# A fused attention and FP4 feed-forward kernel: the gate-times-up tile stored in pairs, its weights loaded from two queues, and each engine's steps in another order

## The chip, the cores and the metric

The kernel runs on one core of a Trainium2 chip. The metric is the device time of one execution in microseconds (us), lower is better. A core has five engines with a queue of instructions each: TensorE (PE, matrix products), VectorE (DVE), ScalarE (ACT), GpSimd (POOL) and SyncE (SP, which here only issues transfers). They meet through semaphores.

## The reference

For 16 batches of 512 rows of 512 features, in f32 (cut to what matters):

```python
x = x + tanh(g_xattn) * xattn(layernorm(x), ctx, ctx, fside, mask, wq, wk, wv, wo)   # 16 heads, 120 keys
x = x + tanh(g_ffn) * ffn(layernorm(x), w_gate, w_up, w_down)

def fp4_quant_dequant(x):                 # blocks of 16 neighbours along the last dimension
    scale = max(max(abs(block)) / 6, 1e-12)
    q = nearest_of_grid(abs(x / scale)) * sign(x) * scale
def fp4_linear(x, w):
    return fp4_quant_dequant(x) @ fp4_quant_dequant(w).T
def ffn(x):                               # 512 -> 1408 -> 512
    h = silu(fp4_linear(x, w_gate)) * fp4_linear(x, w_up)
    return fp4_linear(h, w_down)
```

## The kernel before

**Tiles and steps.** The 8192 rows are 64 tiles of 128 rows, four to a batch (`c` is 0 to 3). Everything is unrolled into steps T = -4 to 65. In one step each engine works on several tiles in different stages: T+4 is loaded and normalised, T+3 gets its queries and scores, T+2 its softmax, T+1 the attention's output, the second normalisation and its quantisation, T the gate and up products (six chunks, `f1(0)` to `f1(5)`, then `silu(c)` on ACT and `mult(c)` on DVE), and T-1 the quantisation of the product `h` (`h_scales`, `h_values`, `h_row`, `h_rounding`, `h_to_grid`, `h_products`), its transpose by a transfer (`hidden_t`) and the down product (`down`). `output()` in step T adds the down product of T-2 to the residual rows. So a step costs what its slowest engine, or the chain between engines, needs. Once in four steps keys are projected (`c` = 0), once values (`c` = 2); in `c` = 1 SP copies the keys' twelve pieces; in `c` = 3 the next batch's context is turned.

**What sets the order.** Each engine has a list of calls, written by hand, one for the steps from 0 on and one for -4 to -1. An engine takes its list strictly in order; a wait holds back all that stands behind it.

**The tile h.** `h` is 128 x 1408 f32, a tile's hidden row of 88 blocks of 16. The weight columns of gate and up are put so that element j of block b lies at position j*88+b. `h_scales` takes the maximum over each block and so reads single words 352 bytes apart (L317). The other passes over `h` read it in the order in which it lies. `hsp` holds two f16 parts of each block's scale (made by POOL, `scale_parts`), `hhl` the quantised rows in two f16 parts.

**The first steps.** Before step 0 all weights are loaded, scaled and split in two f16 parts; gate, up and down weights are quantised too. They go through sixteen jobs in the slots `weights(0)` to `weights(3)` of steps -4 to -1: DVE rounds, PE transposes, ACT takes the result out of PSUM (`down_out`, `pair_out`). All loads are issued by SP.

**ScalarE's tables.** `exps(u)` (four heads' exponentials each, u = 0 to 3) and `silu(c)` need different function tables; a load stands wherever one follows the other.

## Time and profile before

| | |
|---|---|
| median of 3 runs | 2253.48 us (2250.82 to 2256.4) |
| the profiled execution's own time | 2251.02 us |
| its span, first to last instruction | 2249.2 us |
| PE busy | 1999.8 us, 89% |
| DVE busy | 2077.5 us, 92% |
| ACT busy | 1279.4 us, 57% |
| POOL busy | 1389.9 us, 62% |
| granted TensorE clock, mean | 0.973 |

The profiled execution spent 1.8 us outside its span. Two engines are busy for about nine tenths of it. `output()` runs once in a step, 64 times in all, so the distance between two of them is the length of a step.

### The profile page before, as it was taken

How to read it: one execution, taken by the hardware profiler on the slowest of the kernel's cores; microseconds unless marked ns; L12 is line 12 of the kernel's file. 1: busy time of each engine (PE TensorE's matmuls, PEld its weight loads, DVE VectorE, ACT ScalarE, POOL GpSimd, SP SyncE). 2: the span in 40 equal slices, each digit the busy share in tenths (PEclk: the TensorE clock that was granted, in tenths of full speed). 3: DMA queues.
4: the chain of work that ended last, by engine and by line, in shares of the span. 5: the costliest groups of instructions: out<-in, count | busy, mean ns of one | idle time of the engine just before them, and what ended most of it. 6: DMA issues, size and time to landing. Idle time of an engine off the chain costs nothing.

```text
span 2249.2 us, 47873 instructions
## 1 busy us (share of the span) xinstructions
PE 1999.8 (89%) x16200; PEld 1136.9 (51%) x16200; DVE 2077.5 (92%) x4858; ACT 1279.4 (57%) x3430; POOL 1389.9 (62%) x1505
## 2 busy tenths in 40 slices
PE   0245899999999999999999999999999999999995
PEld 0234555555555555555555555555555555555442
DVE  6988899999999999999999999999999999999984
ACT  2456656665566555665566656565656656566520
POOL 2333576676766667666766667666676666766621
PEclk9956999999999999999999999999999999999997
DMA  7012445555555545555555545556454555545531
GB/s 254 14 33 50 88 101 96 110 111 101 99 102 106 118 89 103 104 111 102 101 101 105 120 94 102 100 111 115 95 110 90 117 110 101 101 98 105 99 64 35
DMA packets 700933, 222.98 MB, mean 99 GB/s; under 512 B 676752, under 2 KB 676752, under 8 KB 700688
## 3 DMA queue, kind: packets, MB, share of 16 engines
q1 hardware_dynamic: 700688, 219.93, 49.0%
q8 instruction: 128, 2.10, 0.4%
q14 instruction: 117, 0.96, 0.1%
HBM read 41.95 MB, written 16.78 MB: 26 GB/s over the span
## 4 chain that ended last, share of the span: by engine, by line
PE 46%; DVE 21%; SPq 12%; issue 6%; DMA 5%; POOL 2%; ACT 1%; DVEq 0%; POOLq 0%; ACTq 0%
PE ps_d L1262 7%; PE ps_d L1264 7%; PE ps_d L1263 7%; SPq L498 6%; PE ps_f L1262 6%; PE ps_f L1263 6%; PE ps_f L1264 6%; DMA ha<-hhl 5%; SPq L512 5%; DVE hsc L317 4%; PE ps_s L1357 2%; DVE h L325 1%; DVE h L1068 1%; DVE hhl L346 1%; DVE xn L1107 1%
## 5 line engine op out<-in xcount | busy, mean ns | idle before, releaser
L1262 PE MATMUL ps_f<-WGU,xqT 128*128 128x512 f16 (+1 forms) x1536 | 557.2, 363 | 36.1 <-DVE h L1068 35.8
L1263 PE MATMUL ps_f<-WGU,xqT 128*128 128x512 f16 (+1 forms) x1536 | 556.0, 362 | 0.0
L1264 PE MATMUL ps_f<-WGU,xqT 128*128 128x512 f16 (+1 forms) x1536 | 555.9, 362 | 0.0
L737 ACT ACTIVATE sg<-ps_f,un 128x256 f32<-128x256 f32 (+1 forms) x384 | 174.5, 454 | 594.8 <-PE ps_f L1264 594.0
L595 POOL TENSOR_TENSOR se<-se,gp 128x480 f32<-128x480 f32 x256 | 353.7, 1382 | 212.5 <-ACT se L769 212.5
L769 ACT ACTIVATE se<-se,nmax 128x120 f32<-128x120 f32 x1024 | 389.9, 382 | 64.1 <-DVE nmax L1089 63.1
L599 POOL TENSOR_TENSOR se<-se,rden 128x480 f32<-128x480 f32 x256 | 253.6, 991 | 234.6 <-DVE rden L1119 224.3
L1262 PE MATMUL ps_d<-WD,ha 128*128 128x512 f16 x704 | 268.2, 381 | 33.7 <-DMA ha<-hhl 33.6
L1263 PE MATMUL ps_d<-WD,ha 128*128 128x512 f16 x704 | 267.4, 380 | 0.0
L1264 PE MATMUL ps_d<-WD,ha 128*128 128x512 f16 x704 | 267.3, 380 | 0.0
L1262 PEld LDWEIGHTS ps_f<-WGU,xqT 128*128 128x128 f16 x1536 | 150.2, 98 | 195.3 <-DVE h L1068 52.3
L619 POOL TENSOR_TENSOR xin<-xin,boB 128x512 f32<-128x512 f32 x64 | 160.9, 2514 | 134.2 <-DVE xn L1107 134.2
L1089 DVE CUSTOM_DVE_ANT_0 se<-ps_s,neg 128x120 f32<-128x120 f32 x1024 | 223.7, 277 | 16.1 <-PE ps_s L1357 15.1
L317 DVE TENSOR_REDUCE hsc<-h 128x88 f32<-128x1408 f32 x64 | 231.8, 3621 | 2.2
L1264 PEld LDWEIGHTS ps_f<-WGU,xqT 128*128 128x128 f16 x1536 | 150.5, 98 | 154.8 <-issue 1.4
L1263 PEld LDWEIGHTS ps_f<-WGU,xqT 128*128 128x128 f16 x1536 | 150.6, 98 | 136.3 <-issue 1.1
L769 ACT ACTIVATION_READ_ACCUMULATOR se<-se,nmax 128x1 f32 x1024 | 191.6, 187 | 0.0
L1068 DVE SCALAR_TENSOR_TENSOR h<-ps_f,un,sg 128x256 f32<-128x256 f32 (+1 forms) x384 | 174.1, 453 | 13.2 <-ACT sg L737 13.1
L1262 PE MATMUL ps_p<-xTh,Wq 128*128 128x128 f16 x1024 | 180.0, 222 | 0.8 <-DVE xTl L1212 0.8
L1263 PE MATMUL ps_p<-xTl,Wq 128*128 128x128 f16 x1024 | 179.9, 222 | 0.0
L1264 PE MATMUL ps_p<-xTh,Wq 128*128 128x128 f16 x1024 | 179.7, 222 | 0.0
L642 POOL TENSOR_TENSOR qlo<-p,qhi 128x512 f16<-128x512 f32 x64 | 150.4, 2350 | 12.9 <-ACT qhi L817 10.8
(177 smaller groups left out, 4588.0 us busy)
## 6 DMA issues: line engine op xcount, KB each, us to landing
xin<-in_x SPq DMA_DIRECT2D x64, 256.0 KB, 3.0
qs<-qhi SPq DMA_DIRECT2D x512, 32.0 KB, 1.9
out_rows<-x SPq DMA_DIRECT2D x64, 256.0 KB, 2.7
qs<-qlo SPq DMA_DIRECT2D x256, 32.0 KB, 1.9
cx<-in_ctx SPq DMA_DIRECT2D x16, 240.0 KB, 3.5
mraw<-in_mask_BxSxS_ik SPq DMA_DIRECT2D x64, 60.0 KB, 2.6
gp<-in_fside_BxSxS SPq DMA_DIRECT2D x64, 60.0 KB, 2.8
ks<-khi SPq DMA_DIRECT2D x128, 30.0 KB, 1.9
```

The lines of the kernel that those rows point to most:

```text
L317: done(nc.vector.tensor_reduce(amax, amax_view, AX.X, ALU.max, apply_absolute_value=True))
L595: pool.tensor_tensor(e, e, gp[:, r, :].unsqueeze(1).to_broadcast([P, 4, SK]), ALU.mult)\
L599: pool.tensor_tensor(e, e, rden[:, r, 4 * u:4 * u + 4].unsqueeze(2) .to_broadcast([P, 4, SK]), ALU.mult).then_inc(pr_ok, 1)
L619: pool.tensor_tensor(xin[:, X.ring(4), :], xin[:, X.ring(4), :], boB[:, :], ALU.add)\
L642: pool.tensor_tensor(qlo[:, :, :], p32[:, :].rearrange("p (m r) -> p m r", r=P), qhi[:, :, :], ALU.subtract).then_inc(q_low, 1)
L737: act.activation(sg[:, c % 2, 0:w], ps_f[c % 2][:, 0:w], ACT.Silu, scale=un[:, 4:5])\
L769: last = act.activation(e, e, ACT.Exp, bias=nmax[:, r, i:i + 1], scale=-1.0, accum_out=den[:, r, i:i + 1])
L1068: vec.scalar_tensor_tensor(dst, ps_f[c % 2][:, w:2 * w].rearrange("p (j b) -> p j b", j=BLOCK), un[:, 5:6], sg[:, c % 2, 0:w].rearrange("p ...
L1089: last = vec.tensor_tensor_reduce(se[:, j * SK:(j + 1) * SK], ps_s[u % 2][:, i * SK:(i + 1) * SK], neg[:, r, :], -1.0, 3.4e38, ALU.add, AL ...
L1262: mm(out_, a[0], b[0], start=first, stop=False)
L1263: mm(out_, a[0], b[1], start=False, stop=False)
L1264: return mm(out_, a[1], b[0], start=False, stop=last)
```

## The change

`h` is now stored with pairs inside: element (j, e) of block b at position (j*88+b)*2+e, j = 0 to 7, e = 0 or 1. ScalarE makes this order when it takes the transposed gate and up rows out of PSUM (`pair_out`); the down weights get the same order in `down_halves`. What reads or multiplies `h` by block follows: the maximum is taken over both j and e, the inverse scales are written twice side by side (`twice`) by one more DVE instruction, `hsp` is twice as long. `hrow` has two buffers. `w_up` and the small inputs are issued from ACT's queue. In the last two steps DVE quantises first and adds afterwards, and SP turns before it stores. All lists of calls are new.

```diff
-        hsp = sb("hsp", [P, 2, HB], F16)
-        hrow = sb("hrow", [P, 4])
+        hsp = sb("hsp", [P, 2, 2 * HB], F16)
+        hrow = sb("hrow", [P, 2, 4])
...
+            twice = sc[:, 4:6, :].rearrange("p i b -> p (i b)")
...
-                done(nc.vector.tensor_reduce(amax, amax_view, AX.X, ALU.max, apply_absolute_value=True))
+                done(nc.vector.tensor_reduce(amax, amax_view, AX.X if run == 1 else AX.XY, ALU.max,
+                                             apply_absolute_value=True))
...
-                done(nc.vector.scalar_tensor_tensor(v3, src, TIE, over(inv), ALU.mult, ALU.mult))
+                if run == 1:
+                    done(nc.vector.scalar_tensor_tensor(v3, src, TIE, over(inv), ALU.mult, ALU.mult))
+                else:
+                    done(nc.vector.tensor_scalar(twice.rearrange("p (b e) -> p b e", e=run),
+                                                 inv.unsqueeze(2).to_broadcast([P, nb, run]), TIE, None, ALU.mult))
+                    after()
+                    done(nc.vector.tensor_tensor(v3, v3, over(twice), ALU.mult))
...
-                ve, hq_step, HQ_N, L, hq_abs, h_part, h3, h[:, r, :].rearrange("p (j b) -> p b j", j=BLOCK),
+                ve, hq_step, HQ_N, L, hq_abs, h_part, None, h[:, r, :].rearrange("p (j b e) -> p b j e", j=BLOCK // 2, e=2),
...
+        def down_halves(r, y):
+            inv = d_inv[:, r * HB:(r + 1) * HB].unsqueeze(1).unsqueeze(3).to_broadcast([P, BLOCK // 4, HB, 2])
+            dst = y.rearrange("p (t j b e) -> p t j b e", t=2, j=BLOCK // 4, e=2)
+            src = wd32[:, r, :].rearrange("p (b t e j) -> p t j b e", t=2, j=BLOCK // 4, e=2)
+            return [(dst[:, t, :, :, :], src[:, t, :, :, :], inv) for t in range(2)]
...
-                pool.tensor_tensor(sp[:, 0, :], c9, d9, ALU.subtract).then_inc(parted, 1)
+                pool.tensor_tensor(part(0), wide(c9), wide(d9), ALU.subtract).then_inc(parted, 1)
...
-                pool.tensor_tensor(sp[:, 1, :], sf, sp[:, 0, :], ALU.subtract).then_inc(parted, 1)
+                pool.tensor_tensor(part(1), wide(sf), part(0), ALU.subtract).then_inc(parted, 1)
...
+            for c in range(NCH):
+                load_gu(ac, 1, w_up, c)
...
-                    act.activation(dst[:, :, lo:lo + P], g_banks[t], ACT.Copy).then_inc(wt_out, 1)
+                    run = n * P // 2
+                    for z in range(0, P, run):
+                        last = act.activation(
+                            dst[:, :, lo + z:lo + z + run].rearrange("p m (a e) -> p m a e", e=2),
+                            g_banks[t][:, :, z:z + run].rearrange("p m (e a) -> p m a e", e=2), ACT.Copy)
+                    last.then_inc(wt_out, 1)
...
-                    exps(0); weights(0); exps(1); weights(1); exps(2); exps(3); attention_hi(); queries()
+                    weights(0); exps(0); exps(1); queries(); weights(1); attention_hi(); hidden_magnitude()
...
-                    loads(); side(); store(); keys(); queries(); hidden_t(); probs_t(0); probs_t(1)
+                    loads(); keys(); store(); queries(); side(); hidden_t(); probs_t(0); probs_t(1)
...
+                if T.begun() and not steps_of(T):
+                    hidden_scales(); h_values(); h_row(); h_rounding(); h_to_grid(); h_products(); output()
```

DVE, the head of one step with `c` = 3, before: L1188 is `output()`, L317 the maximum over the blocks of `h`, L325 the values, L1068 `mult(0)` and `mult(1)`, L1206 `middle()` (the attention's rows added).

```order
L1188 SCALAR_TENSOR_TENSOR x<-ps_d,hrow,x 128x512
L317 TENSOR_REDUCE hsc<-h 128x88
...
L323 RECIPROCAL hsc<-hsc 128x88
L325 SCALAR_TENSOR_TENSOR h<-h,hsc 128x1408
...
L1068 SCALAR_TENSOR_TENSOR h<-ps_f,un,sg 128x16x16
L1206 SCALAR_TENSOR_TENSOR x<-ps_d,un,xin 128x512
L337 SCALAR_TENSOR_TENSOR h<-ha,h 128x1408
L1068 SCALAR_TENSOR_TENSOR h<-ps_f,un,sg 128x16x16
L341 SCALAR_TENSOR_TENSOR hhl<-ha,h 128x1408
L1107 TENSOR_SCALAR xn<-xin,mv,rstd 128x512
L346 TENSOR_TENSOR hhl<-hhl,hsp 128x2816
```

And the same place now: L320 is the maximum, L332 the added instruction, L335 the values, L1115 `mult`, L1252 `middle()`.

```order
L1234 SCALAR_TENSOR_TENSOR x<-ps_d,hrow,x 128x512
L320 TENSOR_REDUCE hsc<-h 128x88
...
L327 RECIPROCAL hsc<-hsc 128x88
L332 TENSOR_SCALAR hsc<-hsc 128x176
L335 TENSOR_TENSOR h<-h,hsc 128x1408
...
L347 SCALAR_TENSOR_TENSOR h<-ha,h 128x1408
L1115 SCALAR_TENSOR_TENSOR h<-ps_f,un,sg 128x8x32 x2
L351 SCALAR_TENSOR_TENSOR hhl<-ha,h 128x1408
L1252 SCALAR_TENSOR_TENSOR x<-ps_d,un,xin 128x512
L356 TENSOR_TENSOR hhl<-hhl,hsp 128x2816
L1154 TENSOR_SCALAR xn<-xin,mv,rstd 128x512
```

`mult(0)` moved behind the first rounding pass, and `middle()` behind the second; what stands between `output()` and the third `mult` is the same set of work, with one instruction more.

ACT, a step with `c` = 3, before: `exps` is L769, the queries L814 and L817, the magnitude of `h` L669, `silu` L737, the softmax's high part L748.

```order
L769 ACT_TABLE_LOAD
L769 ACTIVATE se,den<-se,nmax 128x120 x16
L784 ACTIVATE aTh<-ps_a 128x512
L814 ACTIVATE p<-ps_p,bcol,un 128x128 x4
L817 ACTIVATE qhi<-p 128x512
L737 ACT_TABLE_LOAD
L737 ACTIVATE sg<-ps_f,un 128x256
L669 ACTIVATE ha<-h 128x1408
L737 ACTIVATE sg<-ps_f,un 128x256
L748 ACTIVATE ph<-se 128x8x120
L737 ACTIVATE sg<-ps_f,un 128x256 x2
```

And now, with `exps` at L811 and `silu` at L779:

```order
L811 ACT_TABLE_LOAD
L811 ACTIVATE se,den<-se,nmax 128x120 x8
L856 ACTIVATE p<-ps_p,bcol,un 128x128 x4
L859 ACTIVATE qhi<-p 128x512
L826 ACTIVATE aTh<-ps_a 128x512
L697 ACTIVATE ha<-h 128x1408
L779 ACT_TABLE_LOAD
L779 ACTIVATE sg<-ps_f,un 128x256 x2
L811 ACT_TABLE_LOAD
L811 ACTIVATE se,den<-se,nmax 128x120 x4
L790 ACTIVATE ph<-se 128x8x120
L811 ACTIVATE se,den<-se,nmax 128x120 x4
```

The exponentials are split: half stand at the head, half behind `silu(1)`, and a table load stands at each turn. The next two rows after these are `L779 ACT_TABLE_LOAD` and `silu(2)`, `silu(3)`. Four loads stand in a step where there were two, 248 in the program where there were 124.

SP, the head of a step with `c` = 1, before: loads of `xin`, mask and factors (L406, L416, L417), the store (L485), the keys' pieces (L512), the queries' pieces (L498), the transpose of `hhl` (L434).

```order
L406 DMA xin<-in_x 128x512
L416 DMA mraw<-in_mask_BxSxS_ik 128x120
L417 DMA gp<-in_fside_BxSxS_0 128x120
L485 DMA out_rows<-x 128x512
L512 DMA ks<-khi 32x4x120 x8
L512 DMA ks<-klo 32x4x120 x4
L498 DMA qs<-qhi 32x4x128 x4
L498 DMA qs<-qlo 32x4x128 x4
L498 DMA qs<-qhi 32x4x128 x4
L434 DMA_TRANSPOSE ha<-hhl 128x22x128
```

And now, where L529 are the keys, L499 is the store, L515 the queries and L448 the transpose:

```order
L420 DMA xin<-in_x 128x512
L529 DMA ks<-khi 32x4x120 x8
L529 DMA ks<-klo 32x4x120 x4
L499 DMA out_rows<-x 128x512
L515 DMA qs<-qhi 32x4x128 x8
L515 DMA qs<-qlo 32x4x128 x4
L430 DMA mraw<-in_mask_BxSxS_ik 128x120
L431 DMA gp<-in_fside_BxSxS_0 128x120
L448 DMA_TRANSPOSE ha<-hhl 128x22x128
```

The keys moved ahead of the store, which waits for `output()`, and the mask and factor loads moved behind the queries.

## Rows read from the trace of the kernel before

**Rows 1.** The page, section 1: busy time of each engine.
```profile
PE 1999.8 (89%) x16200; PEld 1136.9 (51%) x16200; DVE 2077.5 (92%) x4858; ACT 1279.4 (57%) x3430; POOL 1389.9 (62%) x1505
```

**Rows 2.** Windows, output() to output(): `c` = 1, 2, 3, then 61 steps together.
```profile
core 0: us, PE busy (x) PEld busy (x) DVE busy (x) ACT busy (x) POOL busy (x), PEclk, DMA share, GB/s
1004.76:1038.01 33.25, 29.41 (x237) 16.02 (x235) 29.99 (x74) 20.16 (x61) 20.95 (x24) 1.00 0.65 120
1038.01:1069.43 31.42, 31.42 (x249) 17.71 (x247) 30.26 (x76) 17.89 (x49) 20.77 (x24) 1.00 0.46 89
1069.43:1100.62 31.19, 29.64 (x241) 16.48 (x239) 30.37 (x75) 18.33 (x51) 20.52 (x23) 1.00 0.48 96
281.58:2189.22 1907.64, 1847.19 (x14982) 1035.67 (x14980) 1817.28 (x4411) 1137.71 (x3134) 1272.36 (x1398) 1.00 0.53 103
```

**Rows 3.** Waits in those 61 steps: total us, times, longest.
```profile
PE ps_f L1262 <- DVE h L1068: 31.9, 34, 1.2
PE ps_d L1262 <- DMA ha<-hhl: 13.3, 15, 2.3
```

**Rows 4.** SP's timeline, step with `c` = 1: start, us, instruction.
```profile
1006.14 6.40 SPq L512 DMA_DIRECT2D ks<-khi  x8
...
1015.30 2.52 SPq L498 DMA_DIRECT2D qs<-qhi  x4
...
1023.12 3.31 SPq L434 DMA_TRANSPOSE ha<-hhl  x1
```

**Rows 5.** PE's timeline, same step: the first down product.
```profile
1030.24 0.39 PE L1262 MATMUL ps_d<-WD,ha 128*128 128x512 f16 x1 [2.31 <-DMA ha<-hhl]
```

**Rows 6.** Groups by line and form, DVE: busy us, mean ns.
```profile
L317 DVE TENSOR_REDUCE hsc<-h 128x88 f32<-128x1408 f32 x64 | 231.8, 3621 | 2.2
...
L325 DVE SCALAR_TENSOR_TENSOR h<-h,hsc 128x1408 f32<-128x1408 f32 x64 | 107.9, 1686 | 2.2
...
L325 DVE SCALAR_TENSOR_TENSOR xv<-xn,xsc 128x512 f32<-128x512 f32 x64 | 66.5, 1038 | 2.2
...
L319 DVE TENSOR_SCALAR hsc<-hsc 128x88 f32<-128x88 f32 x64 | 13.9, 217 | 2.2
...
L878 DVE TENSOR_REDUCE xn<-WD 128x88 f32<-128x1408 f32 x4 | 6.5, 1618 | 4.7 <-DMA WD<-in_L_ffn_w_down 4.7
```

**Rows 7.** DVE's timeline, `c` = 3: output(), third mult, next output().
```profile
1069.43 0.75 DVE L1188 SCALAR_TENSOR_TENSOR x<-ps_d,hrow,x 128x512 f32<-128x512 f32 x1 [0.56 <-PE ps_d L1264]
...
1086.82 0.47 DVE L1068 SCALAR_TENSOR_TENSOR h<-ps_f,un,sg 128x256 f32<-128x256 f32 x1
...
1100.62 0.75 DVE L1188 SCALAR_TENSOR_TENSOR x<-ps_d,hrow,x 128x512 f32<-128x512 f32 x1
```

**Rows 8.** ACT's timeline: a table load, exponentials 1 and 16, silu, magnitude, high part.
```profile
999.64 1.28 ACT L769 ACT_TABLE_LOAD   x1
1000.94 0.40 ACT L769 ACTIVATE se<-se,nmax 128x120 f32<-128x120 f32 x1
...
1006.62 0.38 ACT L769 ACTIVATE se<-se,nmax 128x120 f32<-128x120 f32 x1
...
1012.21 0.47 ACT L737 ACTIVATE sg<-ps_f,un 128x256 f32<-128x256 f32 x1
1012.58 1.37 ACT L669 ACTIVATE ha<-h 128x1408 f32<-128x1408 f32 x1
...
1016.47 0.99 ACT L748 ACTIVATE ph<-se 128x960 f16<-128x960 f32 x1
```

**Rows 9.** POOL's low part of the scale, all 64: ns min/median/max, first and last start.
```profile
L577 POOL TENSOR_TENSOR hsp<-hsc,hsp x64: 352/1613/1616, 260.8 to 2228.9; 128x88 f16<-128x88 f32 x64
```

**Rows 10.** DVE's timeline at the end: last mult, output() of tile 62, last maximum.
```profile
2209.91 0.35 DVE L1068 SCALAR_TENSOR_TENSOR h<-ps_f,un,sg 128x128 f32<-128x128 f32 x1 [0.72 <-ACT sg L737]
2216.63 0.75 DVE L1188 SCALAR_TENSOR_TENSOR x<-ps_d,hrow,x 128x512 f32<-128x512 f32 x1 [6.37 <-PE ps_d L1264]
2217.42 3.61 DVE L317 TENSOR_REDUCE hsc<-h 128x88 f32<-128x1408 f32 x1
```

**Rows 11.** DVE's timeline while loading: the last maxima of gate and up.
```profile
56.46 3.54 DVE L878 TENSOR_REDUCE pT<-WGU 128x128 f32<-128x2048 f32 x2 [4.57 <-DMA WGU<-in_L_ffn_w_up]
```

More of the change, by code:

```diff
@@ L292, in program, with quantise @@
         d_banks = [y[:, :].bitcast(F16).rearrange("p (m r) -> p m r", r=P) for y in (ps_d, ps_f[1], ps_f[0])]
-        def quantise(ve, step, n, T, absolute, parted, src, amax_view, v, a, hilo, sc, sp, nb, row):
+        def quantise(ve, step, n, T, absolute, parted, src, amax_view, v, a, hilo, sc, sp, nb, run, row):
             amax, scale, inv = (sc[:, i, :] for i in range(3))
+            twice = sc[:, 4:6, :].rearrange("p i b -> p (i b)")
             k = [0]
@@ L371, in steps_of, with load_gu @@
             return T.exists(NT)
+        def down_halves(r, y):
[3 more added lines that the diff above has]
+            return [(dst[:, t, :, :, :], src[:, t, :, :, :], inv) for t in range(2)]
+        def load_gu(eng, g, w, c):
+            n = CH[c] * BLOCK // P
+            y = wgu32(4 * c, 2 * n).rearrange("p (t k) -> p t k", k=D)
+            rows = w[2 * c * P:(2 * c + n) * P, :].rearrange("(b t e) k -> t e b k", b=CH[c], t=n)
+            for t in range(n):
+                eng.dma_start(y[:, g * n + t, :], rows[t]).then_inc(gu_in[c], 16)
         @block.sync
@@ L513, in keys @@
                                              src[32 * a:32 * a + 32, :, :]).then_inc(ks_in, 16)
-                if T.begun():
-                    loads(); side(); store(); keys(); queries(); hidden_t(); probs_t(0); probs_t(1)
+                if T.begun() and not steps_of(T):
+                    hidden_t(); store()
+                elif T.begun():
+                    loads(); keys(); store(); queries(); side(); hidden_t(); probs_t(0); probs_t(1)
                     quantised_t()
                 else:
-                    side(); keys(); queries(); loads(); probs_t(0); probs_t(1); hidden_t(); store()
+                    keys(); side(); store(); loads(); queries(); hidden_t(); probs_t(0); probs_t(1)
                     quantised_t()
@@ L541, in down @@
             def down(r):
-                pool.tensor_tensor(h[:, r, :].rearrange("p (j b) -> p j b", j=BLOCK),
-                                   wd32[:, r, :].rearrange("p (b j) -> p j b", j=BLOCK),
-                                   d_inv[:, r * HB:(r + 1) * HB].unsqueeze(1).to_broadcast([P, BLOCK, HB]), ALU.mult)\
-                    .then_inc(wv_ok, 1)
+                for dst, src, inv in down_halves(r, h[:, r, :]):
+                    last = pool.tensor_tensor(dst, src, inv, ALU.mult)
+                last.then_inc(wv_ok, 1)
             def low(i):
@@ L563, in _, with scale_parts, wide, part @@
             pool.memset(ph[:, :, :, :, SK:P], 0.0).then_inc(pad_ok, 1)
-            def scale_parts(T, ready, parted, sc, sp, fac):
+            def scale_parts(T, ready, parted, sc, sp, fac, run):
+                def wide(y):
+                    if run == 1:
+                        return y
+                    return y.unsqueeze(2).to_broadcast([P, y.shape[1], run])
+                def part(i):
+                    if run == 1:
+                        return sp[:, i, :]
+                    return sp[:, i, :].rearrange("p (b e) -> p b e", e=run)
                 scale, sf, c9, d9 = (sc[:, i, :] for i in (1, 3, 4, 5))
@@ L983, in value @@
                 if k < KT:
[L984 to L987 removed]
+                    for dst, src, inv in down_halves(k, h[:, k % 2, :]):
+                        last = vec.tensor_tensor(dst, src, inv, ALU.mult)
+                    last.then_inc(wd_ok, 1)
                 else:
@@ new lines, in step @@
+                if T.begun() and not steps_of(T):
+                    hidden_scales(); h_values(); h_row(); h_rounding(); h_to_grid(); h_products(); output()
+                elif T.begun():
+                    inverse(0); output(); hidden_scales(); weights(0); inverse(1); h_values(); h_row()
+                    attention_low(); rows_in(); h_rounding(); mult(0); mult(1); weights(1); h_to_grid()
+                    middle(); h_products(); rows_normal(); middle_norm(); inverse(2); mult(2); prob_low(0)
+                    inverse(3); mult(3); maxima(0); normal2(); values_f32(); row_scales(); weights(2)
+                    rows_low(); x_values(); maxima(1); mult(4); x_rounding(); weights(3); context_low()
+                    prob_low(1); x_to_grid(); values_low(); x_products(); mult(5); maxima(2); maxima(3)
+                else:
+                    hidden_scales(); weights(0); h_values(); h_row(); inverse(0); rows_in(); mult(0); mult(1)
+                    mult(2); attention_low(); h_rounding(); inverse(1); weights(1); mult(3); rows_normal()
+                    middle(); middle_norm(); weights(2); output(); inverse(2); mult(4); rows_low(); h_to_grid()
+                    prob_low(0); normal2(); inverse(3); row_scales(); maxima(0); x_values(); mult(5)
+                    values_f32(); weights(3); prob_low(1); x_rounding(); maxima(1); h_products(); values_low()
+                    x_to_grid(); x_products(); maxima(2); context_low(); maxima(3)
```

154 lines of the change are left out of this document (71 added, 83 removed).

## The prediction

> **What bounds the kernel now.** I read the page's busy line first: DVE 2077.5 us and PE 1999.8 us of a span of 2249.2 [rows 1]. Neither is full, so I asked for windows from one `output()` to the next, because an average hides which engine ends which kind of step. In the step with `c` = 2 PE is busy for all of its 31.42 us [rows 2]; that is a step bound by PE, and the steps with `c` = 0 look alike (the keys' projection costs what the values' does). With `c` = 3 PE has 29.64 us of work in 31.19 and DVE 30.37: bound by DVE. With `c` = 1 PE has 29.41 in 33.25 and DVE 29.99 [rows 2]: bound by neither. The waits say who is late: over 61 steps PE waited 31.9 us for `mult` on DVE and 13.3 us for the transposed hidden rows [rows 3]. SP's timeline shows why that transfer is late with `c` = 1. The keys' twelve pieces stand ahead of the queries' twelve and of the transpose, which is issued at 1023.12, 18.4 us into the step [rows 4]; PE starts the down product at 1030.24, after 2.31 us of waiting [rows 5].
>
> The ceiling follows. In 61 steps, 1907.64 us, PE is busy for 1847.19 [rows 2]. No order of work and no faster DVE takes more than the difference, 60.5 us, out of this stretch. All of it lies in steps with `c` = 1 and 3, some 30 of them, so about 2 us in each.
>
> **The maximum over the blocks.** L317 takes 3.62 us; L878, which also takes 88 maxima of 1408 f32 but reads them as they lie, takes 1.62 us [rows 6]. The price of single words far apart is 2.00 us a tile. In pairs the new view hops half as often. If a hop keeps its price, the new one takes 1.62 + 1.00 = 2.62 us; if a pair is as good as a run, 1.62. The trace has no read in pairs, so both are ends. The other passes over `h`, such as L325 at 1.69 us [rows 6], also jump (their scales start again after each row of 88) and run at nearly the contiguous price, so a jump as such is cheap and it is the single word that costs; I take 1.62. That saves 2.00 us, or 1.00 at the other end. The Trainium skill (DVE Microarchitecture Reference, Measured stream behaviour) says a port keeps its full rate if elements come in runs of at least two neighbouring 4-byte words from an 8-byte boundary, whatever the hop between runs. By that rule the end of 1.62 us is the true one, and the rule is in favour of this change.
>
> **What DVE pays for it.** One more instruction writes 176 values; L319 does 88 in 0.22 us [rows 6], so at about 1 ns an element 0.31 us. The multiplication of 1408 values was 1.69 us with a constant in it and should be about the same without. Net a tile: 2.00 - 0.31 = 1.7 us less. The two rounding passes, the products and `mult` keep their sizes.
>
> **What POOL pays.** The scale's two parts double to 176 elements. The low part has taken 0.35 to 1.61 us for 88, mostly the upper [rows 9]. Twice 0.2 to 1.0 us more a tile; POOL is at 62% and the products on DVE come some 14 us into the step with the parts wanted a microsecond or two earlier, so I cost it at nothing inside, and 0.4 us in the last tile, where nothing covers it.
>
> **The chain through ACT in a new step.** This is where the new order can spoil the gain, so I follow it from `output()` at 0. Before, the third `mult` starts 1086.82 - 1069.43 = 17.4 us after `output()`, and the set of work between them is the same now; less 1.7 that is 15.7. Behind its start lie 1100.62 - 1086.82 = 13.8 us, again the same set [rows 7]. So DVE alone would need 29.5 us. But the third `mult` needs `silu(2)`, and ACT reaches it late: `h_values` ends at 5.7 (`output()` 0.8, maximum 1.6, the small steps 1.3, values 1.7 and gaps), the magnitude takes 1.37, a table 1.28, two silus some 0.4 each, another table 1.28, four exponentials 1.5 (sixteen start 0.38 apart, 1000.94 to 1006.62), the high part 0.9, four more exponentials 1.5, a third table 1.28 and silu(2) 0.47 [rows 8]. Sum: 16.1. `mult` starts at 16.2 and the step ends at 16.2 + 13.8 = 30.0 us. Two table loads more in a step, 2.56 us of ACT, are thus just not covered: they cost 0.5 us, and only where DVE sets the step. Without the margin they would cost their full length.
>
> **Steps by kind.** `c` = 0 and 2: PE's own 31.4 us, DVE 28.7 and ACT below; nothing is gained. `c` = 3: from 31.2 in this sample and 30.9 on average to 30.1, gain 0.8. `c` = 1: the keys no longer wait for the store. SP was free at about 1004.1, keys started at 1006.14 [rows 4], so 2 us are won there; DVE being 1.7 us earlier in the step before may give another 1 to 2; the mask and factor loads in front of the transpose take 0.8 back. The transpose is issued some 16 us into the step where it was 18.4, and lands 7.1 us later (1023.12 to 1030.24), at 23. PE, without its stalls, wants it at 22. So a wait of about 1 us is left of 2.3, and the step is 29.4 + 1 = 30.3, against a mean of 31.8 before, gain 1.5 to 1.6. Steps of both kinds: 15 each, 15 x (0.8 + 1.6) = 36 us. That is 60% of the ceiling, and the 24 us that stay idle are 1.2 in every four steps.
>
> **The last two steps.** Before, DVE was through with tile 63's last `mult` at 2210.26 and waited until 2216.63 to add tile 62, so the last maximum started at 2217.42 [rows 10]. Now it starts at once: 7.2 us earlier. The magnitude of `h` still has to wait for PE to finish tile 62 (2216), which takes back about 1; the shorter maximum and the longer parts of POOL give 1.7 - 0.4 less what that wait swallows. I take 8 us. Step 63 itself keeps about its length: `mult(0)` stands later in it, which PE feels, and the maximum is shorter.
>
> **Loading and steps -4 to -1.** While loading, DVE waits for gate and up rows, 4.57 us before the last ones [rows 11]. With two queues these come sooner but share the bandwidth with what DVE needs first. ACT's copies out of PSUM read with hops now, and the lists of those steps are new. The unknown price here is bounded by DVE's load waits, some 12 us, for a gain; for a loss by as much again, if ACT's 22 copies of 1 us took 1.5. I take a gain of 2, with 8 either way.
>
> **Sum.** Against the profiled execution's own time: 2251.0 - 36 - 8 - 2 = 2205 us. The median of the runs shown, 2253.5, is 0.1% above that execution, which I leave out. Nothing below 0.3%, some 7 us, could be told from no change here.
>
> **Rivals.** *The hop keeps its price.* The maximum takes 2.62. The chain and DVE's own work grow by 1.0: `c` = 3 31.1 (no gain), `c` = 1 30.9 at best (gain 0.9), so 15 x 0.8 or 12 us, the tail 7, loading 2: 2230. For it: L325 over `xn`, one word in 64 bytes, takes 1.04 us for 512 where a whole-rate pass would be near 0.7 [rows 6], so hops do cost singly. Against it: nothing read there in pairs.
>
> *PE is packed.* If DVE runs ahead and the transfers come in time everywhere, nearly all of the 60.5 us goes: 2251 - 55 - 8 - 2 = 2186. Against it: the wait for ACT above.
>
> *The maximum is no faster at all*, being bound by its two-dimensional reduction. DVE then has 0.3 us more; 30.7 + 0.8 in `c` = 3, about as before in `c` = 1, the tail still 6 to 7 less: 2250, no change to speak of.
>
> *Slower: ACT's chain decides.* Magnitude, three tables, eight exponentials, the high part and silu(2) lie in a row, and everything behind the third `mult` on DVE waits. If the chain is later by y than 16.1, all steps with `c` = 1 and 3 grow by y, those with 0 and 2 by what goes beyond about 2 us. At y = 1.5, 30 x 1.5 = 45 us, the whole change is at zero; at y = 3 it is 30 x 3 + 30 x 1 = 120 us, 2325. What could do it: the high part waits for POOL's softmax of quarter 1, which waits for a reciprocal that DVE now does after `output()` and the maximum. Against it: by my reckoning POOL is done with that at 4 to 5 us and asked at 12.
>
> **Chances.** My own case, 2190 to 2222: 0.60. The hop's price, 2222 to 2240: 0.17. PE packed, under 2190: 0.08. No change: 0.05. Slower: 0.10. Faster is thus 0.85, the same 0.05, slower 0.10. The range 2184 to 2240 leaves out the slower case, most of no change, and a corner of the packed one.
>
> **What the new profile would show.** The maximum at 1.6 to 1.7 us, a second TENSOR_SCALAR near 0.3; steps of 31.4, 30.3, 31.4 and 30.1; ACT about 160 us busier (124 loads of 1.28) and DVE about 109 less; DVE waiting for silu(2) a few tenths before the third `mult`; PE's idle time in 61 steps near 24 us; the tail from the last `mult` to the end 31 us where it was 39. The prediction fails if the third `mult` waits over 1.5 us for ACT, if the maximum stays above 2.5, or if `output()` of tile 0 comes over 10 us later than 281.6.

## The result, and the profile after

The change did almost nothing: 2244.67 us median against 2250.82 (17 runs each), a ratio of 0.9975 with a 95% interval of 0.9965 to 0.9984, or 6 us less. Predicted were 2205 us, 2184 to 2240. The profiled execution took 2246.0 us with a span of 2244.2. Section 1 of its page, which answers to [rows 1]:

```profile
PE 2001.3 (89%) x16200; PEld 1139.4 (51%) x16200; DVE 2001.7 (89%) x4924; ACT 1438.3 (64%) x3556; POOL 1397.7 (62%) x1507
```

DVE lost 76 us of work (109 less were forecast), ACT gained 159 (160 were forecast), and the span hardly moved. DVE's groups by form (mean ns behind the busy time) answer to [rows 6]:

```profile
L1173 DVE TENSOR_TENSOR ph<-se,ph 128x960 f16<-128x960 f32 x128 | 179.8, 1405 | 1.3
...
L320 DVE TENSOR_REDUCE hsc<-h 128x88 f32<-128x1408 f32 x64 | 103.7, 1620 | 2.2
L1154 DVE TENSOR_SCALAR xn<-x,mv,rstd 128x512 f32<-128x512 f32 x64 | 62.2, 972 | 0.0
L332 DVE TENSOR_SCALAR hsc<-hsc 128x176 f32<-128x176 f32 x64 | 30.3, 473 | 2.2
```

The maximum takes 1.62 us as forecast, the added instruction (L332) 0.47 instead of 0.31. The windows, for the same stretches as in [rows 2] (`c` = 1, 2, 3, then 61 steps; PEclk is the third number from the end):

```profile
1008.49:1043.07 34.58, 30.86 (x237) 16.46 (x235) 28.05 (x74) 21.83 (x59) 24.71 (x26) 0.95 0.62 120
1043.07:1074.49 31.42, 31.42 (x249) 17.63 (x247) 30.00 (x76) 21.44 (x54) 18.33 (x22) 1.00 0.43 83
1074.49:1105.23 30.74, 30.26 (x256) 17.27 (x254) 29.39 (x75) 21.31 (x54) 20.32 (x23) 1.00 0.51 97
282.07:2192.86 1910.79, 1848.52 (x14983) 1038.37 (x14981) 1747.07 (x4473) 1293.11 (x3264) 1275.62 (x1398) 1.00 0.54 103
```

The 61 steps take 1910.8 us where they took 1907.6: 3 us more, where 36 less were forecast. PE stood idle for 62 us of them, where 24 were forecast. Means of the first 14 steps of each kind, from one `output()` to the next:

| us | c = 2 | c = 3 | c = 0 | c = 1 | first `output()` | tile 61's `output()` to the end |
|---|---|---|---|---|---|---|
| before | 31.42 | 30.90 | 31.39 | 31.82 | 281.6 | 60.0 |
| forecast | 31.4 | 30.1 | 31.4 | 30.3 | 279.6 | 52 |
| after | 31.38 | 30.76 | 31.25 | 32.64 | 282.1 | 51.3 |

So the end came out as forecast, the start nearly, and the steps did not. In the step with `c` = 3, DVE's timeline from `output()` to the next (it answers to [rows 7]):

```profile
1074.49 0.75 DVE L1234 SCALAR_TENSOR_TENSOR x<-ps_d,hrow,x 128x512 f32<-128x512 f32 x1 [0.16 <-PE ps_d L1312]
...
1090.88 0.48 DVE L1115 SCALAR_TENSOR_TENSOR h<-ps_f,un,sg 128x256 f32<-128x256 f32 x1 [0.64 <-ACT sg L779]
1091.28 2.17 DVE L1173 TENSOR_TENSOR ph<-se,ph 128x960 f16<-128x960 f32 x1
...
1094.64 1.10 DVE L1154 TENSOR_SCALAR xn<-x,mv,rstd 128x512 f32<-128x512 f32 x1
```

The third `mult` starts 16.39 us after `output()` (forecast 16.2) behind a wait of 0.64 for `silu(2)`. The surprise stands right behind it: `prob_low(0)` (L1173) takes 2.17 us where it took 1.15. POOL's timeline of the same moment shows what ran beside it, the softmax of quarter 2:

```profile
1091.23 1.20 POOL L623 TENSOR_TENSOR se<-se,gp 128x480 f32<-128x480 f32 x1
1092.58 1.72 POOL L627 TENSOR_TENSOR se<-se,rden 128x480 f32<-128x480 f32 x1
1094.26 1.20 POOL L623 TENSOR_TENSOR se<-se,gp 128x480 f32<-128x480 f32 x1
```

L623 began 0.05 us before DVE and ends at 1092.43; 1.15 from there is 1093.58, and DVE's ended at 1093.45. L627, whose median is 0.99 us, began while DVE's had 0.87 to go and took 1.72. Whoever comes second stands until the first is through, to about 0.1 us. In the same place before, DVE had come first (two rows of DVE, one of POOL):

```profile
1087.21 1.15 DVE L1126 TENSOR_TENSOR ph<-se,ph 128x960 f16<-128x960 f32 x1
1088.28 1.42 DVE L1107 TENSOR_SCALAR xn<-x,mv,rstd 128x512 f32<-128x512 f32 x1
1087.51 1.91 POOL L595 TENSOR_TENSOR se<-se,gp 128x480 f32<-128x480 f32 x1
```

There POOL stood, 1.91 us instead of 1.20, and of DVE's work only `xn` was stretched, 1.42 us where it takes 0.54 undisturbed. The Trainium skill (SBUF — State Buffer, SBUF: two separate sides) has this as a rule: a port pair shared by DVE and GpSimd is an exclusive lock, and a DVE operation in a two-port mode, or one with two SBUF inputs against a GpSimd operation that reads SBUF, and a GpSimd operation hold it for a whole instruction each. The trace agrees: 2.17 us is 1.15 behind the end of L623, to 0.13 us.

In the step with `c` = 1, SP's timeline answers to [rows 4], and PE's two stalls to [rows 5]:

```profile
1008.88 5.61 SPq L529 DMA_DIRECT2D ks<-khi  x8
1014.54 2.53 SPq L529 DMA_DIRECT2D ks<-klo  x4
1017.19 0.51 SPq L499 DMA_DIRECT2D out_rows<-x  x1
1017.83 5.11 SPq L515 DMA_DIRECT2D qs<-qhi  x8
1023.05 2.52 SPq L515 DMA_DIRECT2D qs<-qlo  x4
1025.75 0.45 SPq L430 DMA_DIRECT2D mraw<-in_mask_BxSxS_ik  x1
1026.24 0.43 SPq L431 DMA_DIRECT2D gp<-in_fside_BxSxS  x1
1026.79 3.38 SPq L448 DMA_TRANSPOSE ha<-hhl  x1
```
```profile
1026.92 0.38 PE L1405 MATMUL ps_s<-ks,qs 96*128 96x120 f16 x4 [1.52 <-DMA qs<-qlo]
1033.84 0.51 PE L1310 MATMUL ps_d<-WD,ha 128*128 128x512 f16 x1 [2.20 <-DMA ha<-hhl]
```

The transpose goes out 18.3 us into the step, as late as before (18.4), though 16 was forecast; over 14 such steps it is 18.8 on average, and 18.2 before. The waits over the 61 steps (total us, times, longest) show what is new: PE for the queries' pieces, POOL for the factors, DVE for POOL's mask term and for `silu`.

```profile
POOL neg L638 <- DMA gp<-in_fside_BxSxS: 53.6, 14, 6.0
DVE h L1115 <- ACT sg L779: 45.2, 65, 1.9
DVE se L1136 <- POOL neg L638: 32.8, 14, 4.5
PE ps_s L1405 <- DMA qs<-qlo: 28.3, 14, 2.9
PE ps_d L1310 <- DMA ha<-hhl: 11.9, 11, 2.2
```

And after these two stalls PE runs at the lower of its two clock levels. A window of 2 us in the same step (PE busy with its matmuls in brackets, granted clock third from the end):

```profile
1034.00:1036.00 2.00, 2.00 (x6) 0.74 (x5) 1.93 (x4) 1.98 (x3) 1.83 (x3) 0.50 0.61 138
```

0.50 is 1.2 GHz, 6 matmuls in 2 us; before, at 1.00, the same product ran 14 in 2 us, though PE had stood 2.31 us ahead of it and 0.98 shortly before that. Of 15 steps with `c` = 1, none showed a clock under 0.99 before and 4 do after; these last 33.6 us on average, the other 11 31.9.

### The profile page after: what moved, and what is told of

It reads as the page before. It is cut to its first block, busy times and chain, and to the rows that moved or that the text cites. A ratio compares the mean times of both kernels' runs of the same rounds, so it can differ in the third digit from the quotient of the medians.

```text
span 2244.2 us, 48068 instructions
## 1 busy us (share of the span) xinstructions
PE 2001.3 (89%) x16200; PEld 1139.4 (51%) x16200; DVE 2001.7 (89%) x4924; ACT 1438.3 (64%) x3556; POOL 1397.7 (62%) x1507
## 4 chain that ended last, share of the span: by engine, by line
PE 34%; DVE 19%; SPq 15%; ACT 11%; issue 6%; DMA 5%; POOL 2%; DVEq 0%; ACTq 0%; POOLq 0%
SPq L529 5%; PE ps_f L1310 5%; SPq L515 5%; PE ps_f L1312 5%; PE ps_f L1311 5%; PE ps_d L1310 4%; PE ps_d L1312 4%; PE ps_d L1311 4%; DVE ph L1173 4%; DMA ha<-hhl 3%; ACT se L811 3%; ACT L779 3%; DVE se L1136 2%; SPq L476 2%; DMA xqT<-xhl 2%
## 5 line engine op out<-in xcount | busy, mean ns | idle before, releaser
L623 POOL TENSOR_TENSOR se<-se,gp 128x480 f32<-128x480 f32 x256 | 324.7, 1268 | 213.6 <-ACT se L811 213.6
L811 ACT ACTIVATE se<-se,nmax 128x120 f32<-128x120 f32 x1024 | 389.4, 382 | 1.5
L779 ACT ACTIVATE sg<-ps_f,un 128x256 f32<-128x256 f32 (+1 forms) x384 | 167.0, 452 | 290.9 <-PE ps_f L1312 289.1
L627 POOL TENSOR_TENSOR se<-se,rden 128x480 f32<-128x480 f32 x256 | 290.9, 1136 | 89.8 <-DVE rden L1166 68.2
L1115 DVE SCALAR_TENSOR_TENSOR h<-ps_f,un,sg 128x256 f32<-128x256 f32 (+1 forms) x384 | 168.7, 452 | 56.3 <-ACT sg L779 56.0
L856 ACT ACTIVATE p<-ps_p,bcol,un 128x128 f32<-128x128 f32 x256 | 96.2, 457 | 149.3 <-PE ps_p L1312 149.3
L811 ACT ACTIVATION_READ_ACCUMULATOR se<-se,nmax 128x1 f32 x1024 | 191.6, 187 | 0.0
L647 POOL TENSOR_TENSOR xin<-xin,boB 128x512 f32<-128x512 f32 x64 | 84.2, 1315 | 167.0 <-DVE xn L1154 167.0
L1173 DVE TENSOR_TENSOR ph<-se,ph 128x960 f16<-128x960 f32 x128 | 179.8, 1405 | 1.3
```

Source lines behind the costliest of these rows:

```text
L623: pool.tensor_tensor(e, e, gp[:, r, :].unsqueeze(1).to_broadcast([P, 4, SK]), ALU.mult)\
L627: pool.tensor_tensor(e, e, rden[:, r, 4 * u:4 * u + 4].unsqueeze(2) .to_broadcast([P, 4, SK]), ALU.mult).then_inc(pr_ok, 1)
L779: act.activation(sg[:, c % 2, 0:w], ps_f[c % 2][:, 0:w], ACT.Silu, scale=un[:, 4:5])\
L811: last = act.activation(e, e, ACT.Exp, bias=nmax[:, r, i:i + 1], scale=-1.0, accum_out=den[:, r, i:i + 1])
L1115: vec.scalar_tensor_tensor(dst, ps_f[c % 2][:, w:2 * w].rearrange("p (j b) -> p j b", j=BLOCK // 2), un[:, 5:6], sg[:, c % 2, 0:w].rearran ...
L1173: vec.tensor_tensor(ph[:, u, 1, :, 0:SK], se[:, 8 * u * SK:8 * (u + 1) * SK].rearrange("p (h k) -> p h k", k=SK), ph[:, u, 0, :, 0:SK], AL ...
```

## The experiments

All ratios are to the kernel before on the same chip, with a 95% interval. "Steps" are the means of each kind in the order 2, 3, 0, 1.

**pairs_old_lists.** Each engine's list for the steps from 0 on as before; layout, start and last steps as after. ACT's and SP's as an example:

```diff
-                    weights(0); exps(0); exps(1); queries(); weights(1); attention_hi(); hidden_magnitude()
+                    exps(0); weights(0); exps(1); weights(1); exps(2); exps(3); attention_hi(); queries()
...
-                    loads(); keys(); store(); queries(); side(); hidden_t(); probs_t(0); probs_t(1)
+                    loads(); side(); store(); keys(); queries(); hidden_t(); probs_t(0); probs_t(1)
```

> The changed kernel, but the lists of calls of all five engines for steps 0 to 63 are those of before; pairs, loads, the lists of steps -4 to -1 and the two last steps stay new. Theory A (the cheaper maximum is a real relief, and the new lists of steps 0 to 63 give it away): c = 3 falls from 30.9 to about 29.8 us, because DVE sets that step and has 1.4 us less; c = 1 from 31.8 to about 31.3; the kernel is about 2251 - 15 x 1.6 - 8 = 2219, some 25 us under the changed kernel. Theory B (steps 0 to 63 are held by something that a faster DVE does not touch): steps stay at 31.4, 30.9, 31.4, 31.8 and the kernel is at 2243, as the changed one.

2239.73 us, 0.9956 [0.9943, 0.9969]; steps 31.42, 30.71, 31.42, 31.87. This is near theory B. DVE is busy for 79 us less than before, 1.2 a tile, and with the old order that is worth 4 us in the 61 steps: DVE arrives earlier at `attention_low()` and waits there for ACT, where it waited 2.7 us in all before.

```profile
DVE aTl L1241 <- ACT aTh L826: 64.7, 59, 1.4
```

**lists_only.** The other half: the kernel before with all the new lists (steps -4 to -1 too), layout, loads and last steps as before.

> The kernel before with all the new lists of calls, for steps -4 to 63, but with h, its weights, its loads and the last two steps as before. Theory A (the new lists are worse in themselves and only the pairs made up for it): DVE's 1.4 us a step come back on top of the chain, c = 3 is at about 32.1, c = 1 at about 33.5, kernel about 2251 + 15 x 3 = 2295. Theory B (the lists are neutral or better): within 10 us of 2251.

2288.47 us, 1.0172 [1.0158, 1.0186]; steps 32.55, 31.40, 32.21, 32.31. The lists alone cost some 39 us, in the direction of theory A but not where it said: `c` = 2 and 0 grew most. `prob_low(0)` takes its 1.15 us here, and in pairs_old_lists too; it meets POOL's softmax only when new lists and pairs come together.

**side_first.** After, with mask and factors first on SP again.

```diff
-                    loads(); keys(); store(); queries(); side(); hidden_t(); probs_t(0); probs_t(1)
+                    loads(); side(); keys(); store(); queries(); hidden_t(); probs_t(0); probs_t(1)
```

> The changed kernel with one call moved on SP: the mask and factor loads stand ahead of the keys again, as before, no longer behind the queries' pieces. Theory A1 (with c = 1 the mask arrives late, POOL makes neg late, and maxima(0) on DVE waits 2.3 us): the 32.8 us of waiting of DVE for neg in 14 of these steps goes, c = 1 falls from 32.6 to 31.3 or so, the kernel to about 2244 - 15 x 1.3 = 2225. Theory A2 (the late queries' pieces and the late transpose hold PE in that step, and the mask only waits beside them): neg's wait goes, but c = 1 stays over 32 and the kernel within 5 us of 2244.

2259.72 us, 1.0045 [1.0032, 1.0058]; steps with `c` = 1 33.59: slower than either theory said. DVE's wait for the mask term goes and PE's for the queries' pieces grows:

```profile
PE ps_s L1405 <- DMA qs<-qlo: 41.5, 14, 3.8
```

9 of 15 steps with `c` = 1 now show the lower clock. The mask's wait was not what ended last.

**two_tables.** After, with the eight late exponentials back in one row with the others on ACT: two table loads in a step.

```diff
-                    weights(0); exps(0); exps(1); queries(); weights(1); attention_hi(); hidden_magnitude()
-                    weights(2); silu(0); weights(3); silu(1); exps(2); prob_hi(0); exps(3); silu(2); silu(3)
+                    weights(0); exps(0); exps(1); exps(2); exps(3); queries(); weights(1); attention_hi()
+                    hidden_magnitude(); weights(2); silu(0); weights(3); silu(1); prob_hi(0); silu(2); silu(3)
```

> The changed kernel with exps(2) and exps(3) back behind exps(1) on ACT, so that a step has two table loads and not four. Theory A (the chain magnitude, tables, exponentials, silu(2) sets c = 3): DVE no longer waits 0.64 us for silu(2), c = 3 falls from 30.76 to about 30.1, ACT is 155 us less busy; c = 1 moves little; the kernel loses about 10 to 15 us, to 2232. Theory B (ACT is beside the path): c = 3 stays at 30.75 within 0.1 and the kernel within 4 us of 2244. If the queries, now 1.5 to 3 us behind more exponentials, come later, c = 1 gets longer and the kernel is slower than 2244.

2203.06 us, 0.9792 [0.9778, 0.9805], 42 us less than after; steps 31.45, 29.25, 31.36, 31.29. Theory B fell, and A's 2232 was 29 us too high. `c` = 3 fell to PE's own time. But ACT's two loads are only part of the tale: DVE is busy for 55 us less, with the same instructions. The next run asks which of the two it is, the chain through ACT or the overlap with POOL.

**prob_low_first.** After, four table loads and all, with one DVE operation moved.

```diff
-                    middle(); h_products(); rows_normal(); middle_norm(); inverse(2); mult(2); prob_low(0)
+                    middle(); h_products(); rows_normal(); middle_norm(); inverse(2); prob_low(0); mult(2)
```

> The changed kernel, four ScalarE table loads as it has them, and one DVE operation moved: prob_low(0) ahead of the third mult instead of behind it. Its input has been ready since 1087.55 in the traced step, and DVE stands idle for 0.64 us there. Theory A (the loss is an overlap: prob_low(0), 1.15 us by itself, takes 2.17 us because POOL's softmax of quarter 2 runs at the same time, and DVE waits 0.64 us for silu besides): prob_low's mean falls from 1.41 to about 1.16 us, the third mult moves 0.5 us later and everything behind it 1.6 us earlier; steps with c = 3 go from 30.76 to about 29.3, those with c = 1 by 0.5 to 1, the whole to 2205 to 2220. Theory B (only the time at which ScalarE delivers silu counts, and prob_low is slow for a reason of its own): prob_low stays at 1.4 us or more, steps with c = 3 change by 0.5 us at most, the whole stays at 2235 to 2245.

2206.23 us, 0.9802 [0.9786, 0.9818]; steps 31.34, 29.25, 31.36, 31.29, the same as two_tables, and the whole near enough to it that the intervals overlap. ACT's busy time stays at 1440.9. DVE's two groups over the steps (window 282 to 2180), first here, then in two_tables; after, they had 1415 and 980 ns:

```profile
L1173 DVE TENSOR_TENSOR ph<-se,ph 128x960 f16<-128x960 f32 x120 | 144.7, 1206 | 1.5 <-ACT ph L790 0.4
L1154 DVE TENSOR_SCALAR xn<-x,mv,rstd 128x512 f32<-128x512 f32 x61 | 34.4, 564 | 0.0
```
```profile
L1173 DVE TENSOR_TENSOR ph<-se,ph 128x960 f16<-128x960 f32 x120 | 138.9, 1157 | 1.5 <-ACT ph L790 0.4
L1154 DVE TENSOR_SCALAR xn<-x,mv,rstd 128x512 f32<-128x512 f32 x61 | 35.0, 574 | 0.0
```

In a step with `c` = 3 DVE now comes first and POOL is the one that stands, where it has time (L611 took 0.55 us in the step shown of after, and takes 1.47 here). DVE, then POOL:

```profile
1070.99 1.24 DVE L1173 TENSOR_TENSOR ph<-se,ph 128x960 f16<-128x960 f32 x1
1072.16 0.47 DVE L1115 SCALAR_TENSOR_TENSOR h<-ps_f,un,sg 128x256 f32<-128x256 f32 x1
...
1084.58 0.75 DVE L1234 SCALAR_TENSOR_TENSOR x<-ps_d,hrow,x 128x512 f32<-128x512 f32 x1 [0.21 <-PE ps_d L1312]
```
```profile
1071.18 1.47 POOL L611 TENSOR_TENSOR rstd<-mv,mhalf 128x1 f32<-128x1 f32 x1
```

The third `mult` starts at 1072.16, 16.84 us after that step's `output()` (1055.32), later than in after; yet the step is 1.5 us shorter. What counts is when both, `mult` and `prob_low(0)`, are through: 17.2 us after `output()` here (1072.16 + 0.4, when the next row starts), 18.9 in after (1093.37). Of these 1.7 us (1.65 before rounding) the overlap makes 1.0 (2.17 less 1.15), and the wait for `silu(2)`, which `prob_low(0)` now fills, 0.64. `xn`, 1.10 in the step of after, is back at 0.54. Over the window the two groups lose 49.5 us (169.8 + 58.8 less 144.7 + 34.4) and the wait for `silu` 34.8 (43.3 to 8.5). So theory A holds with both of its parts, the larger one by these rows being the overlap; B's wait was real, but it could be filled. The move ends both at once, and no run ends one of them alone, so the shares are read from the rows and not tested.

**singles_two_tables.** The kernel before with the new lists, and two_tables' list on ACT.

> The kernel before (hidden values one by one, no own last steps, all loads from one queue) with the new lists and with exps(2) and exps(3) right behind exps(1) on ScalarE, so two table loads in a step. It is the kernel of run two_tables without the pairs, and tells what the pairs are worth once the order is right. Theory A (the maximum's 1.7 us a tile are on the path whenever DVE sets the step): steps with c = 3 at 30.8 to 31.0 instead of 29.25, with c = 1 32.0 or more instead of 31.29, the whole 2245 to 2260, some 45 to 55 us over two_tables, 8 of them from the last steps. Theory B (with the tables gone DVE has spare time, and the order alone brings the gain): c = 3 at 29.3 to 30.0, the whole 2210 to 2225.

2275.46 us, 1.0114 [1.0095, 1.0133]; steps 32.47, 31.13, 32.30, 31.72. Against two_tables the layout, with the start and last steps that go with it, is worth 72 us here, more than either theory said, and in steps with `c` = 0 and 2 as well. By the ratios, the order without the layout costs 26 us, the layout without the order brings 10, both together 47.

**scores_later.** two_tables, with PE's scores and DVE's first maxima later.

```diff
-                    output_projection(); f1(2); f1(3); rows_t(); scores(0); context_t(); keys_values(); f1(4)
-                    scores(1); weights(1); f1(5); scores(2); down(0, 0, 4); scores(3); down(1, 4, 8)
+                    output_projection(); f1(2); f1(3); rows_t(); context_t(); keys_values(); f1(4)
+                    scores(0); weights(1); f1(5); scores(1); down(0, 0, 4); scores(2); down(1, 4, 8)
...
-                    inverse(3); mult(3); maxima(0); normal2(); values_f32(); row_scales(); weights(2)
+                    inverse(3); mult(3); normal2(); values_f32(); row_scales(); weights(2)
```

> As two_tables, with the scores of the four head groups moved later on PE, each by about one f1 product (the first behind the fifth f1 instead of ahead of context_t), and the maxima of the first group on DVE behind the fifth mult. Steps with c = 1 take 31.29 us there and PE has about 29.3 us of work in them. Theory A (in those steps PE stands still for the queries' pieces, 11.2 us over 14 steps, and DVE for the mask term, 27.9 us over 14, because the first scores come before the transfers do): both waits go, c = 1 falls to 29.8 to 30.3 and the whole to 2183 to 2192. Theory B (the transposed hidden rows are what is late, behind 24 pieces and the factor loads on SP's queue, and the other waits only stand in front of it): the wait of the down product grows by what the others lose, c = 1 stays at 31.0 or more, the whole at 2198 to 2208, or later, since the softmax of the next step now starts later.

2213.36 us, 0.9836 [0.9814, 0.9857]; `c` = 1 32.0. A fell. B has the direction: the down product's wait grew from 14.2 us in two_tables to 30.6. The whole is above B's 2208, and what B only mentioned came on top, the later softmax: DVE waited 40.9 us for `prob_hi`, and ACT for POOL's softmax.

```profile
DVE ph L1173 <- ACT ph L790: 40.9, 15, 4.2
ACT ph L790 <- POOL se L627: 46.8, 17, 4.3
```

**no_own_last.** two_tables without the own order in the last steps.

```diff
-                if T.begun() and not steps_of(T):
-                    hidden_scales(); h_values(); h_row(); h_rounding(); h_to_grid(); h_products(); output()
-                elif T.begun():
+                if T.begun():
```

> As two_tables, without the own order of SP and DVE in the last steps. Tests the term for the last two steps by itself. Theory A (the last tile's maximum starts 7.2 us earlier with it, of which the shorter maximum's part stays without it): 7 to 8 us more than two_tables, 2210 to 2211, and the steps before stay as they are. Theory B (the 8.7 us shorter end came from the pairs and from the table loads dropped there): 2 us more at most.

2213.71 us, 0.9833 [0.9808, 0.9859]. From tile 61's `output()` to the end 59.0 us, in two_tables 52.0: the own order is worth 7 us in the traces, as theory A has it. The medians are 10.7 apart, but this run's four times spread over 10.7 (2206.98 to 2217.63).

**store_later.** two_tables with `store()` behind `hidden_t()` on SP.

> As two_tables, with the store of the output rows behind the transpose of the hidden rows on SP's queue. In a step with c = 1 SP issues without a pause from the keys' first piece (992.17) to the transpose (1009.73), the store takes 0.64 us of that, and PE waits 2.4 us for the transposed rows. Theory A (the length of SP's queue sets the steps with c = 1): each of them gets 0.6 us shorter, 31.29 to about 30.7, the whole to 2193 to 2197. Theory B (the mask term and the queries' pieces are what ends last): nothing that can be measured, 2201 to 2206.

2192.12 us, 0.9746 [0.9728, 0.9764]; `c` = 1 30.43. One issue of 0.64 us out of SP's row shortens each such step by 0.86: SP's queue sets it, theory A. The transpose goes out 17.0 us into the step on average, 17.6 in two_tables.

**keys_from_act.** store_later, with four of the keys' pieces issued by ACT where it stands idle.

```diff
-                        for part, src in enumerate((khi, khi, klo)):
+                        for part, src in enumerate((khi, khi, klo)[:2 if T.begun() else 3]):
...
+                        for a in range(4):
+                            ac.dma_start(ks[64:96, a:H:4, :], klo[32 * a:32 * a + 32, :, :]).then_inc(ks_in, 16)
```

> As store_later, and the keys' last four of twelve pieces are issued by ScalarE behind prob_hi(0), where it stands idle for 3.8 us in two_tables. SP's queue is 2.5 us shorter in a step with c = 1, so that the transpose could go out some 14 us into the step, when its rows are ready, and the mask and factors with it. Theory A (the queue): steps with c = 1 fall to PE's own 29.3 to 29.6 us, the whole to 2172 to 2182. Theory B (a transfer's time from issue to landing, or DVE's scores, takes over): c = 1 stays above 30.3, the whole above 2188.

2169.78 us, 0.9643 [0.9626, 0.9661]; `c` = 1 28.93. The step and the whole are a little below theory A's range. In the step shown the transpose goes out 14.2 us after `output()` (14.5 on average) and PE never stops. SP, then windows of that step and of the 61 steps:

```profile
977.42 5.60 SPq L529 DMA_DIRECT2D ks<-khi  x8
...
992.58 3.40 SPq L448 DMA_TRANSPOSE ha<-hhl  x1
```
```profile
978.40:1007.24 28.84, 28.84 (x237) 16.09 (x235) 27.37 (x75) 18.42 (x52) 21.44 (x24) 1.00 0.61 111
280.73:2116.05 1835.32, 1831.30 (x14973) 1038.32 (x14971) 1692.81 (x4473) 1133.96 (x3144) 1290.36 (x1398) 1.00 0.57 107
```

**one_load_queue.** two_tables, with `w_up` and the small inputs issued by SP again.

```diff
-            for c in range(NCH):
-                load_gu(ac, 1, w_up, c)
...
                 load_gu(sp, 0, w_gate, c)
+                load_gu(sp, 1, w_up, c)
```

> As two_tables, with all loads of the start issued by SP again. Tests the term for the start: output() of the first tile comes at 282.5 us in two_tables, and at 274.1 in singles_two_tables, which has the same lists, one queue and single hidden values. Theory A (the second queue costs, because ScalarE issues for 38 us before its first work and the gate and up rows compete with what DVE needs first): the first output() at 275 to 278, the whole at 2195 to 2199. Theory B (the pairs cost it, in the copies out of PSUM and the scales of the down rows, and the second queue helps or does nothing): the first output() at 282 to 287, the whole at 2203 to 2208.

2193.78 us, 0.9753 [0.9729, 0.9777]; the first `output()` at 269.75 us instead of 282.49. Theory B fell, and the gain is larger than theory A's (275 to 278). The chain of it in two_tables: ACT issues until 38.1 us, so its weight copies start late, POOL's first product waits for them, and the reduction over partitions that DVE needs stands behind that product. POOL's timeline, in two_tables and then with one queue:

```profile
43.68 4.07 POOL L569 TENSOR_TENSOR Wq<-xin,Wq 128x2048 f16<-128x2048 f32 x1 [21.28 <-ACT xin L751]
54.12 0.38 POOL L558 PARTITION_ALL_REDUCE wsc<-wmp  x1 [6.36 <-issue]
```
```profile
28.37 4.07 POOL L578 TENSOR_TENSOR Wq<-xin,Wq 128x2048 f16<-128x2048 f32 x1 [11.14 <-ACT xin L750]
38.77 0.38 POOL L567 PARTITION_ALL_REDUCE wsc<-wmp  x1 [6.33 <-issue]
```

**all_repairs.** keys_from_act with one_load_queue's loads.

> keys_from_act with the loads of one_load_queue. The two repairs act in different stretches: one load queue brought output() of the first tile from 282.5 to 269.8 us, keys_from_act shortened the steps behind it. Theory A (they add): keys_from_act's 2170 less 11 to 13 us, the whole at 2155 to 2160, the first output() at 268 to 271, steps as in keys_from_act (31.42, 29.25, 31.35, 28.93). Theory B (an earlier start only moves the transfers of the first steps against each other): 2163 to 2170.

2158.22 us, 0.9590 [0.9574, 0.9606]. They add, and this version beats both kernels: 92 us under before and 86 under after.

## Why the prediction was wrong

The 61 steps came out 39 us over the forecast, start and end within 3. By the table's means the steps with `c` = 1 make some 35 of them and those with `c` = 3 some 10; the other two kinds came out about 3 better. Moving one DVE operation (prob_low_first) takes 38 us back. None of the three signs by which the prediction would know its failure came: the third `mult` waited 0.64 us, the maximum took 1.62, the first tile was 0.5 us late.

**The maximum: right.** 1.62 us, the price of a contiguous read; the rival that kept the hop's price fell. The rule of the Trainium skill (Vector Engine (DVE) Microarchitecture Reference, Measured stream behaviour), by which this end is the true one, agrees with the trace.

**The added instruction: mis-sized.** 0.47 us, not 0.31; in the last tiles it takes 0.25. In the traced step it ran beside POOL's L627 (1077.31 to 1078.29), so this too is mostly overlap.

**POOL's longer parts: right.** The two parts of the scale went from 0.37 and 1.61 us in the median to 1.87 and 0.52, so 0.4 more a tile, and DVE waits for them 0.9 us in all.

**The chain through ACT in `c` = 3: the start right, the rest wrong.** This step failed: "`mult` starts at 16.2 and the step ends at 16.2 + 13.8 = 30.0 us". 16.39 was measured for the start, and 14.35 for the rest (30.74 less 16.39). "13.8 us, again the same set" took durations as properties of the instructions. It held 1.15 for `prob_low(0)` and 1.42 for `xn`, which POOL had already stretched; now they took 2.17 and 1.10, together 0.7 more. (One short reciprocal, `inverse(1)`, also left this set for the other side of `output()`.) Undisturbed, and with the wait for `silu(2)` filled or gone, the step reaches PE's 29.25: prob_low_first and two_tables, which change different engines, both show it.

**Steps with `c` = 1: the larger miss, in two places.** The forecast was 30.3, measured 32.64. It rests on the transpose going out at 16, and that came out at 18.8 on average. The first place is its start: "2 us are won there", and "another 1 to 2" for an earlier DVE. The keys' pieces start 1.3 us earlier against `output()` than before (0.3 for 1.6, on average), and no more. The overlap is behind this, though not in these steps, where `prob_low(0)` takes 1.19 us. It lies in the step before, with `c` = 0: 1.45 us for `prob_low(0)` on average and 0.87 of waiting for `silu` make `prob_low(1)` late. SP waits for it (5.5 us here) and issues in order behind it: the transposes of `ph` and `xhl`, the load of `xin`, then the keys at 1008.88. DVE, then SP:

```profile
1002.97 1.20 DVE L1173 TENSOR_TENSOR ph<-se,ph 128x960 f16<-128x960 f32 x1
```
```profile
1004.34 1.80 SPq L476 DMA_TRANSPOSE pT<-ph  x1
1006.32 1.75 SPq L459 DMA_TRANSPOSE xqT<-xhl  x1
```

In two_tables and prob_low_first the keys start 1.2 and 1.1 us earlier still and the transpose goes out at 17.6 and 17.8; both have `c` = 1 at 31.29, 1.35 less than after. The lower clock is part of that: 4 steps with it in after, 2 in two_tables, none in prob_low_first, worth 0.5 us a step in after. The second place is what stands between the keys and the transpose. For "the mask and factor loads in front of the transpose take 0.8 back" 1.0 was measured, and the store, which stood ahead of the keys and now stands behind them, takes 0.64 that the prediction doesn't count. store_later and keys_from_act show that SP's queue then sets this step to the end. I also overlooked that the first scores and maxima of a tile now come before its queries' pieces and its mask do; side_first and scores_later show that repairing these waits alone, by moving the wait to another engine, makes it worse.

**The ceiling: not one.** "No order of work and no faster DVE takes more than 60.5 us" out of the 61 steps; keys_from_act takes 72.3, because PE's busy time itself fell from 1847.2 to 1831.3 with the same matmuls. Why is open: before has no step with `c` = 1 at the lower clock, and its 29.41 against 28.84 in a step at full clock wasn't taken apart.

**The start: right in sum by luck, wrong in parts.** +0.5 against -2 ± 8. The second load queue, taken as help or harm of unknown size, costs 12.7 us; the new lists of steps -4 to -1 (lists_only's first `output()` comes at 274.6) give back 7, and the pairs some 4 (274.1 in singles_two_tables to 269.8).

**The last steps: right.** 8.7 us less, 8 forecast; 7 of them are the own order's.

**The rivals.** "ACT's chain decides" named the right place in `c` = 3, and was true in part: DVE waited 45.2 us for `silu` in the 61 steps. By its own sum, 0.3 us of lateness (16.39 for 16.1) would have cost 9 us; the larger part, by the rows, was the overlap, which stood in no rival.
